# Convolution filters built per tile of four features instead of per group of eight, with a rearranged opening and no dummy products on TensorE

**Profiler page.** How to read it: one execution, slowest core, us unless ns; L and a number is a source line. 1 busy time by engine, 2 the same in 40 slices (tenths; PEclk the granted TensorE clock), 3 DMA queues, 4 the chain that set the end, 5 groups by cost and what they waited for, 6 DMA issues and landing times.

```text
span 350.2 us, 7507 instructions
## 1 busy us (share of the span) xinstructions
PE 308.2 (88%) x2870; PEld 233.0 (67%) x2870; DVE 217.0 (62%) x631; ACT 98.5 (28%) x141; POOL 24.5 (7%) x53
## 2 busy tenths in 40 slices
PE   0116681999999999999999999999999999999995
PEld 0013671587877778686969686868777786868663
DVE  6995789657665666567565767476656554534232
ACT  1779830232323232313040312223232020201000
POOL 5220310000200020002000110002000000000000
PEclk9999986799999999999999999999999999999998
DMA  7919701869191938365654748292919292823011
GB/s 270 414 41 247 293 1 58 222 221 342 47 347 61 302 128 291 128 229 205 214 209 157 277 133 290 80 350 65 354 45 314 92 325 96 280 81 122 2 61 60
DMA packets 31485, 65.26 MB, mean 186 GB/s; under 512 B 6506, under 2 KB 7914, under 8 KB 31468
## 3 DMA queue, kind: packets, MB, share of 16 engines
q1 hardware_dynamic: 31468, 65.03, 53.6%
HBM read 55.55 MB, written 8.68 MB: 183 GB/s over the span
## 4 chain that ended last, share of the span: by engine, by line
PE 84%; DVE 13%; issue 1%; DMA 1%; POOL 0%; ACT 0%; DVEq 0%; ACTq 0%
PE lin L536 52%; PE conv L520 25%; PE lin L555 4%; DVE w_lo L613 3%; PE lin L577 1%; PE k_sums L499 1%; DVE x_lo L765 1%; DVE x_top L747 1%; DMA rate<-rates 1%; PE z_turned L547 0%; DVE ex_p L613 0%; DVE kern L717 0%; DVE y L613 0%; DVE sm_n L613 0%; DVE phase L681 0%
## 5 line engine op out<-in xcount | busy, mean ns | idle before, releaser
L536 PE MATMUL lin<-w_hi,y_hi 128*128 128x364 f16 x384 | 122.9, 320 | 0.1
L536 PE MATMUL lin<-w_hi,y_lo 128*128 128x364 f16 x384 | 122.6, 319 | 0.0
L536 PE MATMUL lin<-w_lo,y_hi 128*128 128x364 f16 x384 | 122.6, 319 | 0.0
L520 PE MATMUL conv<-x_hi,toep 128*128 128x256 f16 (+7 forms) x1024 | 102.5, 228 | 4.1 <-DVE y L613 4.1
L520 PE MATMUL conv<-x_lo,toep 128*128 128x256 f16 (+7 forms) x512 | 95.7, 227 | 0.0
L520 PEld LDWEIGHTS conv<-x_hi,toep 128*128 128x128 f16 x1024 | 79.6, 98 | 8.4 <-issue 4.5
L435 ACT ACTIVATE y_hi<-y 128x1024 f16<-128x1024 f32 x16 | 16.9, 1057 | 146.1 <-DVE y L613 146.1
L613 DVE SCALAR_TENSOR_TENSOR y<-conv,y_scale,mask 128x256 f32<-128x256 f32 x64 | 27.8, 479 | 41.0 <-PE conv L520 40.9
L536 PEld LDWEIGHTS lin<-w_hi,y_lo 128*128 128x128 f16 x384 | 37.5, 98 | 22.7 <-issue 0.8
L536 PEld LDWEIGHTS lin<-w_hi,y_hi 128*128 128x128 f16 x384 | 37.5, 98 | 21.1 <-issue 1.2
L536 PEld LDWEIGHTS lin<-w_lo,y_hi 128*128 128x128 f16 x384 | 37.7, 98 | 20.7 <-issue 0.8
(11 more groups left out here) (157 smaller groups left out, 261.9 us busy)
## 6 DMA issues: line engine op xcount, KB each, us to landing
toep<-kernels SPq DMA_DIRECT2D x14, 2048.0 KB, 9.3
xc<-x_cols SPq DMA_DIRECT2D x16, 512.0 KB, 4.2
res<-x_rows SPq DMA_DIRECT2D x16, 512.0 KB, 9.3
out<-res SPq DMA_DIRECT2D x15, 512.0 KB, 3.1
w_raw<-weights SPq DMA_DIRECT2D x4, 1092.0 KB, 8.2
toep<-kernels SPq DMA_DIRECT2D x8, 512.0 KB, 9.5
swapped<-wave SPq DMA_DIRECT2D x12, 64.0 KB, 2.4
res<-lora_b SPq DMA_DIRECT2D x1, 512.0 KB, 12.7
```

The costliest lines, as they stand in the source:

```text
L520: mm = pe.matmul(conv[h // 2][:, h % 2, d:BLOCKS], toep[:, u, part, h, d * P:(d + 1) * P], x[:, u, h, 0:n], start=(d == 0 and part == 0 an ...
L536: mm = pe.matmul(lin[c][:, 0:CH], first[:, u, k], second[:, k, c * CH:(c + 1) * CH], start=(k == 0 and first is y_hi and second is w_hi), ...
```

**Starting point.**

| | value |
|---|---|
| median of 3 runs | 352.45 us |
| profiled execution | 352.15 us |
| its span | 350.2 us |
| TensorE busy | 308.2 us (88%) |
| VectorE busy | 217.0 us (62%) |
| ScalarE busy | 98.5 us (28%) |
| GpSimd busy | 24.5 us (7%) |

**Task.**

```python
def _get_kernel(log_dt, C, log_A_real, A_imag, length):
    Cc = C[..., 0] + 1j * C[..., 1]
    dt = jnp.exp(log_dt)
    A = -jnp.exp(log_A_real) + 1j * A_imag
    dtA = A * dt[:, None]
    P = dtA[:, :, None] * jnp.arange(length, dtype=jnp.float32)
    Cs = Cc * (jnp.exp(dtA) - 1.0) / A
    K = 2.0 * jnp.einsum('hn,hnl->hl', Cs, jnp.exp(P)).real
    return K
# x: 32 batches x 64 features x 1024 positions; 64 waves per feature
u_m = u * mask[:, None, :]
y = irfft(rfft(u_m, n=2 * Lq) * rfft(kernel, n=2 * Lq))[..., :Lq]
y = (y + u_m * D[:, None]) * mask[:, None, :]
# linear layer over positions, RANKS = (8, 16, 32, 64)
out = jnp.einsum('bsd,od->bso', y, W) + b
scores = y @ gate_w.T + gate_b                 # the best rank r is selected
lora = y @ A[:r, :].T @ B[:, :r].T
result = x + out + lora
```

**Modification.** Filters are made per tile: the tables hold four features, two sets of waves alternate, and the Toeplitz tiles are loaded in two halves with a semaphore each. The ramp products of the phase move from GpSimd to VectorE, and those of the damping become the scale of eight small exponentials on ScalarE. The scale of x comes from a sum of squares on ScalarE instead of a maximum on VectorE. In the opening, TensorE convolves tiles 0 and 1 and then runs the first linear layer block by block of the weights (three column groups for each block) with the low-rank part of tile 0 inside the third convolution; the queues of the other engines are ordered for it, small filter products stand between parts of the convolutions, and lora_b and the bias have buffers of their own instead of those of the residual. The eight products of constants are gone.

```diff
+            def damp_waves(g, r):
+                if later(g, 2):
+                    act.wait_ge(wave_set, g - 1)
+                for s in range(2):
+                    for h in range(HT):
+                        of = slice(g * HT + h, g * HT + h + 1) if isinstance(g, int) else bass.ds(g * HT + h, 1)
+                        ins = act.activation(damp[:, r, s, h], ramp[:], ACT.Exp, scale=decay[:, s, of])
+                ins.then_inc(damp_set, 1)
 
             def turn_waves(g):
                 act.wait_ge(wrapped_set, g + 1)
 
                 act.activation(phase[:], phase[:], ACT.Sin, bias=quarter_rad[:], scale=-TURN).then_inc(trig_set, 1)
+
+            def square_x(t, u):
+                act.wait_ge(xc_in[u], uses(t, u))
+                if later(t, 2):
+                    act.wait_ge(x_sum_done, t - 1)
+                act.activation(x_squares[:], xc[:, u].rearrange("p h i b -> p (h i b)"), ACT.Square,
+                               accum_out=x_energy[:, u:u + 1]).then_inc(x_energy_set, 1)
+                act.wait_ge(x_energy_set, t + 1)
+                act.activation(x_square[:, u:u + 1], x_energy[:, u:u + 1], ACT.Copy).then_inc(x_square_set, 1)
 
...
+            square_x(0, 0)
             act.wait_ge(rates_set, 1)
             act.activation(sm["tanh"][:], decay[:, 0], ACT.Tanh, scale=0.5).then_inc(half_set, 1)
-            damp_waves(0)
+            act.wait_ge(consts_set, 1)
+            damp_waves(0, 0)
+            damp_waves(1, 1)
             act.wait_ge(turns_set, 1)
             act.activation(sm["sin"][:], turns[:, 0], ACT.Sin, scale=0.5 * TURN).then_inc(half_set, 1)
             act.activation(sm["cos"][:], turns[:, 0], ACT.Sin, bias=quarter_all[:], scale=0.5 * TURN)\
                 .then_inc(half_set, 1)
+            turn_waves(0)
             square_w(0)
-            turn_waves(0)
-            square_w(1)
             square_w(2)
+            turn_waves(1)
+            square_w(4)
             split_x(0, 0)
-            for k in range(3, BLOCKS):
-                square_w(k)
-            damp_waves(1)
-            turn_waves(1)
+            square_w(6)
+            square_x(1, 1)
+            damp_waves(2, 0)
+            turn_waves(2)
             split_x(1, 1)
-            for k in range(BLOCKS):
+            for k in range(4):
                 split_w(k)
+            split_y(0, 0)
+            for k in range(4, BLOCKS):
+                split_w(k)
+            square_x(2, 0)
+            damp_waves(3, 1)
+            turn_waves(3)
             act.wait_ge(b_in, 16)
-            act.activation(b_hi[:], b_raw, ACT.Copy).then_inc(b_hi_set, 1)
+            act.activation(b_hi[:], b_raw[:], ACT.Copy).then_inc(b_hi_set, 1)
             act.wait_ge(bias_in, 32)
             act.activation(b_low[HALF:P], bias_raw[HALF:P], ACT.Copy).then_inc(bias_hi_set, 1)
             act.wait_ge(rows_set, 1)
-
-            def step(i, t, u):
-                if u == 1 and known(i + 2, GROUPS):
-                    damp_waves(i + 2)
+            split_x(2, 0)
+            split_y(1, 1)
+            damp_waves(4, 0)
+            split_z(0, 0)
+            turn_waves(4)
+
+            def step(t, u):
+                if known(t + 1, TILES):
+                    square_x(t + 1, 1 - u)
+                if known(t + 3, TILES):
+                    damp_waves(t + 3, 1 - u)
                 if known(t, TILES):
                     split_y(t, u)
-                if known(t + 1, TILES) and later(t, 1):
+                if known(t + 1, TILES):
                     split_x(t + 1, 1 - u)
-                if later(t, 1):
-                    split_z(t - 1, 1 - u)
-                if u == 1 and known(i + 2, GROUPS):
-                    turn_waves(i + 2)
-
-            run_steps(act, step)
+                split_z(t - 1, 1 - u)
+                if known(t + 3, TILES):
+                    turn_waves(t + 3)
+
+            run_steps(act, step, 1)
...
+            def between(t, h):
+
+                if (t, h) == (0, 1):
+                    sum_reach(1)
+                    sum_squares(1, 1)
+                    sum_weights()
+                if (t, h) == (0, 3):
+                    swap_waves(2, 0)
+                if (t, h) == (1, 1):
+                    sum_waves(2, 0)
+                if (t, h) == (2, 2):
+                    sum_waves(3, 1)
+                    turn_z(0)
+                if (t, h) == (2, 3):
+                    multiply_z(0)
+
...
+            def first_linear():
+
+                pe.wait_ge(y_lo_set, 1)
+                for k in range(BLOCKS):
+                    pe.wait_ge(w_lo_set, k + 1)
+                    for c in (2, 0, 1):
+                        multiply(0, 0, c, k)
+                    if k == 3:
+                        sum_reach(2)
+                    if k == 5:
+                        sum_squares(2, 0)
+
...
             pe.wait_ge(consts_set, 1)
-            sum_tops(0, 0)
-            swap_waves(0)
+            sum_squares(0, 0)
+            swap_waves(0, 0)
             pe.wait_ge(sizes_set, 1)
             pe.matmul(k_bound_sum, ones[:], k_sizes[:], start=True, stop=True).then_inc(bound_done, 1)
-            sum_waves(0)
+            sum_waves(0, 0)
             sum_reach(0)
-            pe.wait_ge(x_chain, 1)
-            sum_tops(1, 1)
-            pe.wait_ge(w_square_set, 1)
-            pe.wait_ge(x_chain, 4)
-            pe.matmul(w_sum, ones[:], w_square[:], start=True, stop=True).then_inc(w_sum_done, 1)
-
-            for _ in range(WARM_UP):
-                pe.matmul(lin[0][:], ones[:], bc(ones[:], 1, [P, 4, P]), start=True, stop=True)
-
-            def step(i, t, u):
+            swap_waves(1, 1)
+            sum_waves(1, 1)
+            convolve(0, 0)
+            convolve(1, 1)
+            first_linear()
+
+            def step(t, u):
                 if known(t, TILES):
-                    pe.wait_ge(x_lo_set, t + 1)
                     convolve(t, u)
-                if isinstance(t, int) and t == 0:
-                    sum_waves(1)
-                if known(t + 1, TILES) and later(t, 1):
-                    sum_tops(t + 1, 1 - u)
-                if u == 1 and known(i + 1, GROUPS):
-                    sum_reach(i + 1)
-                if later(t, 1):
-                    linear(t - 1, 1 - u, i + 1 if u == 0 and known(i + 1, GROUPS) else None)
+                if known(t + 1, TILES):
+                    sum_squares(t + 1, 1 - u)
+                    sum_reach(t + 1)
+                linear(t - 1, 1 - u, t + 2 if known(t + 2, TILES) else None)
 
...
+            def multiply_ramp(g):
+
+                if later(g, 1):
+                    dve.wait_ge(wave_set, g)
+                    dve.wait_ge(wrapped_set, g)
+                for s in range(2):
+                    ins = tt(phase[:, s], bc(turns[:, s, features(g)], 2, [P, HT, STEP]), bc(ramp[:], 1, [P, HT, STEP]),
+                             ALU.mult)
+                ins.then_inc(phase_set, 1)
+                dve.wait_ge(phase_set, g + 1)
+                dve.tensor_scalar(whole[:], phase[:], quarter[:], MAGIC, ALU.add, ALU.add).then_inc(whole_set, 1)
+
...
             take_kernels(0)
+            wrap_phases(1)
+            scale_x(0, 0)
+            scale_y(0)
+            finish_waves(1, 1)
+            weigh_waves(1, 1)
             split_x(0, 0)
-            top_x(1, 1)
-            scale_y(0)
-            wrap_phases(1)
+            take_kernels(1)
+            multiply_ramp(2)
+            wrap_phases(2)
+            set_mask()
+            sum_w()
             scale_x(1, 1)
-
-
-            dve.wait_ge(len_in, 16)
-            link(dve.tensor_copy(len_f[:], len_i[:]))
-            settle()
-            link(tt(mask[:], bc(pos_f[:], 2, [P, BLOCKS, BATCH]), bc(len_f[:], 1, [P, BLOCKS, BATCH]), ALU.is_lt))
-            settle()
-            link(dve.tensor_scalar(mask[:], mask[:], 0.5, None, ALU.mult))
-            settle()
             scale_w()
             unscale_y(0)
-            finish_waves(1)
-            weigh_waves(1)
-            split_x(1, 1)
-            for k in range(W_EARLY):
-                split_w(k)
+            scale_y(1)
+            unscale_y(1)
+            finish_waves(2, 0)
             dve.wait_ge(gate_in, 16)
+            dve.wait_ge(mask_set, 1)
...
+            take_y(0, 0, 0)
+            split_x(1, 1)
+            weigh_waves(2, 0)
+            take_y(0, 0, 1)
+            split_w(0)
+            split_y(0, 0)
+            split_w(1)
+            take_kernels(2)
+            for k in range(2, 5):
+                split_w(k)
+            multiply_ramp(3)
+            wrap_phases(3)
+            for k in range(5, BLOCKS):
+                split_w(k)
+            scale_x(2, 0)
+            take_y(1, 1, 0)
+            take_y(1, 1, 1)
+            split_x(2, 0)
+            finish_waves(3, 1)
+            scale_y(2)
+            unscale_y(2)
+            pick_rank(0, 0)
+            weigh_waves(3, 1)
+            split_b()
+            split_z(0)
```

(178 more changed lines are left out.)

246 lines of the change are left out of this document (122 added, 124 removed).

**Estimate beforehand.** TensorE, full from 70 us on, bounds the kernel, so only the opening up to the third convolution can give time: 5 - 2 + 4 + 7 + 2.5 - 2 = 14.5 us, so about 338 us, 8 times in 10 between 331 and 346.

**Outcome.** Faster: a run takes 2.6% less time than it did.

The changed kernel takes 342.8 us (median of 4 runs, 342.32 to 343.28) against 351.69 us before (the median with a fourth run): ratio 0.9743, 95% interval 0.97 to 0.9787. Its profiled span is 340.5 us, before 350.2.

A forecast was written before the change was run, and what follows sets the result against it.

The forecast's parts named there:

- The loop was forecast to stay full: From 70 us on: TensorE never stops (80.00 busy of 80.00 at clock 1.00), so only the opening can give time.
- The feared wait for the rank choice: Middle tiles: longer VectorE and ScalarE queues cost TensorE some 1.5 us in each of 13, about 20 us; slower 0.06.
- First convolution 5 us earlier: Opening: the first convolution starts 5 us earlier, counting the constant products (3.44 us) it had stood behind.
- 2 us charged for the low clock: Opening: 2 us taken off the gain because the first convolution starts at the low clock.
- 4 us for the wait for y: Opening, 40 to 45 us: the second convolution runs while y is read, gaining 4 us.
- 9.5 us for the first linear layer: Opening: 7 us from no longer waiting for all weight splits, plus 2.5 from no restart at half clock.
- 2 us for new waits at the third tile: Opening: 2 us taken off for waits for the third tile's x and the low-rank part inside the third convolution.

**Why the prediction was right in mechanism and 5 us too hopeful.**

**The main cause.** The change lets the first linear layer run beside VectorE's weight splits instead of behind them. Before, TensorE stood idle for 7.2 us, from 52.7 to 59.9 us, waiting for the maximum of the third x tile and the reach of the second group of filters, which VectorE made only after all weight splits, and then ran five microseconds at granted clock 0.50. After, the layer starts at 46.1 us, right behind the second convolution, at clock 1.00. With this one wait put back into the changed kernel, it took 349.9 us instead of 342.8, which is 7.1 of the 8.9 us gained. The opposite trial bounds it from the other side: the kernel before with VectorE's queue reordered, buffers of their own for lora_b and the bias, and their split behind the rank choice took 346.2 us, 5.2 us less, with everything else old. The same wait taken out alone, without those buffers, gave nothing clear of the noise (351.2 us): the layer started 6.6 us earlier, but then TensorE waited 3.7 us for the rank choice, worked at clock 0.50 from 65 to 70 us and waited for the load of the third Toeplitz tile, so that the third convolution started only 1.5 us earlier. So a gate is worth its wait only up to the next gate.

**The loop was forecast to stay full: right.** ScalarE's busy time rose from 98.5 to 161.9 us and its table loads from 14 to 28 in the two groups of the loop, and none of it shows: from the second linear layer on, TensorE needed 269.5 us before and 270.0 after. The feared wait for the rank choice appears once, for 0.45 us.

**First convolution 5 us earlier, 2 us charged for the low clock: the start was priced too high.** It started 3.2 us earlier (29.87 against 33.07 us): the prediction had only looked at the constant products, but TensorE waited 4.0 us there for the load of the first Toeplitz half. Its first quarter took 2.9 us, and 1.5 us with the constant products put back, its second 2.1 and 1.5, so the charge for the low clock was about right. The convolution ended some 1.5 us earlier, where 3 were forecast. With the constant products put back the kernel took 344.2 us, with an interval that overlaps the changed kernel's: the products are not needed, since TensorE then only waits 1.9 us ahead of the second convolution.

**4 us for the wait for y, 9.5 us for the first linear layer: right in sum, in part by luck.** The second convolution ended 6.6 us earlier (forecast 5 - 2 + 4 = 7). The wait for y, 4.1 us, is gone as forecast; with it went a start of the second convolution at half clock (granted clock 0.71 from 45 to 50 us before, 1.00 after), which the prediction had not counted and which made up for the first convolution. The third convolution started 16.4 us earlier (forecast 16.5): 0.9 of it because the low-rank part of the first tile now comes later, and less 0.9 for a new wait for the third x tile.

**The step that failed: 2 us for new waits at the third tile.** The prediction took off 2 us for the third tile's x and for the low-rank part inside the third convolution. Over the hand-over from the opening to the loop, from the start of the third convolution to that of the second linear layer, TensorE needed 12.34 us, before 6.15; so 6.2 us were given back there. Of these, 4.2 are waits: 0.5 for the split of lora_b that the low-rank part needs, 0.6 for the fourth tile's waves, and 3.1 for the squares of the fourth tile. The low-rank part itself took 0.9 us, and the wait for the third tile's x, 0.9 us, came on top, ahead of this stretch. So what the prediction named came out near its 2 us; the fourth tile's queue, which cost 3.7 us more, it never followed.

The last wait is named after ScalarE, but ScalarE was idle for 3.85 us in front of it, waiting for phases that stand at the end of VectorE's queue. The start of the second linear layer moves with that queue: in five runs VectorE came to its work on the turned low-rank part at times from 63.6 to 71.9 us, and TensorE's sum of the squares followed 6.2 to 6.3 us later in each. With TensorE's two sums moved behind the layer's first column group the wait vanished and no time was gained (344.4 us): 1.6 us for the waves and 2.0 us for the rank choice, both from VectorE, took its place, and the clock fell behind them. Two attempts to take work from VectorE do not show the price. With the low parts of three weight blocks left out, 3.9 us of VectorE's work ahead of the hand-over, the kernel took 342.3 us, 0.5 less, which is within the noise: VectorE then waited 2.3 us for a swap of waves by DMA. The split of lora_b moved to GpSimd made it 345.7 us, because GpSimd blocked VectorE earlier. What is shown is that VectorE runs nearly without a gap from 61 to 79 us and hands over late; how much a better order there would give back stays open.

**What to carry to other kernels.**

When a wait of the busiest engine is taken out, look up what would have held it next, in the queue of loads too: here the removal of a wait of 7.2 us gave nothing measurable alone, and 5.2 us once the buffers and the order behind it were freed too. Price the hand-over from an opening to the loop by adding up the queue of the helper engine between the two, not by the waits that the old trace shows. A wait's label names who came last: where the named engine was idle itself, follow it one step further before moving anything.

**What the runs showed of the hardware.**

GpSimd and VectorE block each other. While GpSimd subtracted two tiles (52.92 to 58.80 us), a weight split of VectorE took 3.44 us instead of 1.3 and a one-column product 1.55 instead of 0.15; the split ended 1.15 us after GpSimd's first instruction, the product together with its second. The kernel before shows it small: two VectorE instructions of 0.22 us took 0.64 and 0.65 us under GpSimd's ramp products at 8.2 to 9.4 us, and 0.22 in the kernel after, where GpSimd has none. It shows the other direction too: two ramp products on GpSimd took 3.08 us from 41.07 us on, while VectorE split weights until 43.7 us, and 1.2 us elsewhere. The Trainium skill, page "SBUF — State Buffer", section "Who interferes with whom", says that a VectorE instruction with two SBUF inputs contends with a GpSimd instruction that reads SBUF, and that the one that issues later blocks; the trace agrees for the weight split and the one-column product. The first of the two short instructions, 0.64 us, reads one tensor only, so that sentence does not cover it.

A switch of ScalarE's function table costs its 1.28 us and no more: in the kernel after, the copy in front of one load ends at 28.82 us, the load runs from 28.83 and the exponential behind it starts at 30.13. The Trainium skill, page "ScalarE: Activation LUTs", section "What ACT_TABLE_LOAD costs", states 1283 ns for the load, which the trace shows too, and about 1380 ns of draining on top, which it does not show here; the measurement decides.

The granted clock fell behind some of TensorE's gaps, and the length of a gap alone does not tell which. Before, it stood at 0.50 (1.2 GHz) from 55 to 65 us, behind 7.2 us of idle time. In the profiled execution after, it stayed at 1.00 (2.4 GHz) from 70 us on behind a gap of 3.1 us; with the constant products put back it stood at 0.50 from 70 to 75 us behind a gap of 3.1 us at the same place. For the first products the column is no guide: from 30 to 35 us after, it shows 1.00, yet the first quarter of the first convolution took 2.9 us against 1.5 behind the constant products.
